# Reordering the last quarter of a sparse cross-attention and its filter kernel around one transfer queue

## The chip, the cores and the metric

The kernel runs on one core of a Trainium2 chip. The metric is the device time of one execution in microseconds; three runs of the kernel before gave a median of 782.62 us (781.31 to 782.62).

## What is computed

Three blocks with residuals: a cross-attention with a state-space filter and a feed-forward layer, a banded self-attention, and a mixture of 16 experts. The change lies in the first one. Cut to what matters:

```python
scores = einsum('bthd,bghd->bhtg', x_text @ Wq, x_vision @ Wk) / sqrt(DH)   # 4 batches, 4 heads, 128 x 2048
topv, topi = top_k(scores, 32); probs = softmax(topv)
attn_mean = (probs at topi, zero elsewhere).mean(heads)
c_t = einsum('btg,bgd->btd', attn_mean, x_vision @ Wv)
x = layernorm(x_text) * g_norm_in + b_norm_in
scale_in, shift_in = split(c_t @ W_film_in + b_film_in)
x = x * (1 + mod_gate * scale_in) + mod_gate * shift_in
K = 2 * real(einsum('dn,dnl->dl', dC, exp(dtA * arange(L))))      # the filter, 512 x 128
y = irfft(rfft(x) * rfft(K)) + x * D_skip
```

## The kernel before, in words

Every engine has its program written out by hand; the engines meet through named semaphores. The order on an engine is the order of the lines.

**The loop over heads.** 16 heads i (4 batches of 4) go through VectorE: chunk_maxima(i), masked(i - 2) (L990, which keeps the weights above the 32nd largest), threshold(i), and settle for each pair. ScalarE makes the exponentials (L618), POOL adds the four masked heads of a batch: add_head(1), (2), (3) of each batch are L429 and twice L434 (each in two halves). attended_rows(b) (TensorE L1243, from DS in TT) transposes the sum, ScalarE copies it to AT (L627), and context_rows(b) (L1319, 32 matmuls) multiplies it with the context CTX of the batch, which SP loads (load_ctx, L283). ScalarE copies the result to CC (L633 or L774), TensorE transposes it (attended), ScalarE copies it to CCT.

**The filter.** It is made in four quarters q beside the heads. ScalarE makes turns (L644, L652), VectorE whole(q) (L997, L998), POOL fractions(q) (L442, L444), ScalarE sines (L658, L659) and sizes (L666, L673), POOL magnitudes(q): L450, then two DMAs that swap the halves of the partitions (L453), then L455 and L456. powers(q) (L464 to L466) is three multiplications that need the swap; for q = 3 VectorE does them (last_powers, L1056 to L1058), ahead of masked(14) and masked(15). lags(q) on TensorE (L1338) and diagonal(q) on VectorE (L1004, L1006) follow. After diagonal(3) SP stores the filter (L359), waits, and loads it back transposed as KRAW; VectorE adds D_skip (L1095, semaphore kraw), TensorE transposes it (kt2_ps), ScalarE copies it to KTD, and three matmuls (L1444) make its spectra.

**After the heads.** TensorE makes c_t of the first three batches (L1427), ScalarE copies it to CTT (L763) and normalizes the text to XL (text_norm, L755). POOL multiplies and shifts XL: gains(b), L471 and L472. film_in(b) on TensorE (L1389), modulate(b) on VectorE (L1085 to L1089, semaphore x2), transform(b) on TensorE (L1412). modulate(b) first waits for gains(b).

TensorE stands in this order behind L1427: lags(3), film_in(0), transform(0), attended_rows(3), context_rows(3), KRAW transposes, attended(3), spectra, film_in(1). POOL at the end of the heads: magnitudes(3), gains(0), add_head(14), add_head(15), gains(1 to 3). VectorE: last_powers, masked(14), masked(15), diagonal(3), modulate(0), L1095. SP: Wv; both film biases (wait steps at 4, which POOL raises at the end of L456); the fourth context (waits cc_ps at 3, raised at the end of context_rows(2)); the four parts of W_film_out (masked at 14 and at 16); the store of the filter.

Of the kernel before, what the change touches and what calls it, by code (L numbers as in the profile page):

```python
# [10 lines left out]
P = 128  # L11
# [94 lines left out]
def build(nc, I, out, xrows, yrows, kdram):  # L106
# [3 lines left out]
    with ctx:  # L110
# [170 lines left out]
        def _(eng):  # L281
            def load(dst, src, sem):
                eng.dma_start(dst, src).then_inc(S_[sem], 16)  # L283
# [9 lines left out]
            def load_ctx(b):  # L293
                for k in range(GC):
                    load(CTX[:, 4 * k:4 * k + 4, :], ctxv[b, :, 4 * k:4 * k + 4, :], f"ld_ctx{k}")
# [46 lines left out]
            load(B_IN, I["b_in"].partition_broadcast(P), "ld_vin")  # L342
            eng.wait_ge(S_["s_ps"], GC * NPH)
            load(WV[:, :, :], I["Wv"].rearrange("(k p) n -> p k n", p=P), "ld_wv")
            eng.wait_ge(S_["steps"], 4)
            for v, a in ((BFI, "b_film_in"), (BFO, "b_film_out")):
                load(v.rearrange("p a b -> p (a b)"), I[a].partition_broadcast(P), "ld_bf")
            eng.wait_ge(S_["cc_ps"], 3)
            load_ctx(3)
            eng.wait_ge(S_["masked"], NT - 2)  # L350
            for k in range(2):
                load(WFO[k], I["W_film_out"][k * P:(k + 1) * P, :], "ld_wfo")
# [56 lines left out]
        def _(eng):  # L409
# [27 lines left out]
            def fractions(q):  # L437

                eng.wait_ge(S_["whole"], q + 1)
                if 1 <= q < 3:  # L440
                    eng.wait_ge(S_["masked"], XH * q + 1)
                eng.tensor_tensor(ZA, ZA, MA, ALU.subtract).then_inc(S_["frac"], 1)  # L442
                for half in (slice(0, LB // 2), slice(LB // 2, LB)):
                    last = eng.tensor_tensor(ZT[:, half, :], ZT[:, half, :], MGN[:, half, :], ALU.subtract)  # L444
                last.then_inc(S_["frac"], 1)

            def magnitudes(q):

                eng.wait_ge(S_["trig"], 2 * q + 1)
                eng.tensor_tensor(PM, ZA, MA, ALU.mult).then_inc(S_["pm"], 1)  # L450
                eng.wait_ge(S_["pm"], q + 1)
                for lo, hi in ((0, NST), (NST, 0)):
                    eng.dma_start(PW[hi:hi + NST], PM[lo:lo + NST]).then_inc(S_["swap"], 16)  # L453
                eng.wait_ge(S_["trig"], 2 * q + 2)
                eng.tensor_tensor(ZT[:, 0:LB // 2, :], ZT[:, 0:LB // 2, :], MGN[:, 0:LB // 2, :], ALU.mult)  # L455
                eng.tensor_tensor(ZT[:, LB // 2:LB, :], ZT[:, LB // 2:LB, :], MGN[:, LB // 2:LB, :], ALU.mult)\  # L456
                   .then_inc(S_["steps"], 1)

            def powers(q):

                eng.wait_ge(S_["masked"], XH * q + 3)
                eng.wait_ge(S_["swap"], 32 * (q + 1))
                a1, a2 = (v[:, q * P:(q + 1) * P].unsqueeze(2).broadcast_to([P, P, LA]) for v in (A1, A2))
                link(eng.tensor_tensor(PM, PM, a1, ALU.mult))  # L464
                link(eng.tensor_tensor(PW, PW, a2, ALU.mult))
                eng.tensor_tensor(PM, PM, PW, ALU.subtract).then_inc(S_["powers"], 1)  # L466

            def gains(b):

                eng.wait_ge(S_["xn"], b + 1)  # L470
                link(eng.tensor_tensor(XL[:, b, :], XL[:, b, :], G_IN, ALU.mult))  # L471
                eng.tensor_tensor(XL[:, b, :], XL[:, b, :], B_IN, ALU.add).then_inc(S_["xlg"], 1)  # L472
# [53 lines left out]
            for i in range(2, NT + 2):  # L526
                q, k = divmod(i, 4)
                if k == 0 and 1 <= q < 4:
                    powers(q - 1)
                if i == NT:  # L530
                    eng.wait_ge(S_["ld_vin"], 32)
                    gains(0)
                add_head(i - 2)
                if k == 2 and 1 <= q < 4:
                    fractions(q)
                if k == 3 and q < 4:
                    magnitudes(q)
            for b in range(1, B):
                gains(b)
            eng.wait_ge(S_["gate"], 4)  # L540
# [31 lines left out]
        def _(eng):  # L572
# [48 lines left out]
            def attended_rows(b, part):  # L621

                for k in part:
                    eng.wait_ge(S_["at_ps"], 4 * b + k + 1)
                    if b and k == 0:
                        eng.wait_ge(S_["cc_ps"], b)
                    eng.activation(AT[:, 4 * k:4 * k + 4, :], PS[:, 5 + k % 2, :]  # L627
                                   .rearrange("p (a b) -> p a b", b=P), ACT.Copy).then_inc(S_["at_sb"], 1)
# [121 lines left out]
                    if q >= 2:  # L750
                        attended(q - 2)

            def text_norm(b):

                eng.activation(XL[:, b, :], XT[:, b, :], ACT.Identity, bias=NB2[:, b:b + 1],  # L755
                               scale=RS2[:, b:b + 1]).then_inc(S_["xn"], 1)

            eng.wait_ge(S_["nb"], 1)
            eng.wait_ge(S_["masked"], NT - 3)
            text_norm(0)  # L760
            for k in range(KD):
                eng.wait_ge(S_["ct_ps"], k + 1)
                eng.activation(CTT[:, k, 0:3 * T], PS[:, k, 0:3 * T], ACT.Copy, scale=MG[:, 0:1])\  # L763
                   .then_inc(S_["ct_sb"], 1)
            for b in range(1, B):
                text_norm(b)
            eng.wait_ge(S_["ld_bf"], 32)
            for v in (BFI, BFO):
                eng.activation(v[:, 0, :], v[:, 0, :], ACT.Identity, bias=c("one"), scale=MG[:, 0:1])\
                   .then_inc(S_["gate"], 1)  # L770
                eng.activation(v[:, 1, :], v[:, 1, :], ACT.Copy, scale=MG[:, 0:1]).then_inc(S_["gate"], 1)
            attended_rows(3, range(4))
            eng.wait_ge(S_["cc_ps"], B)
            eng.activation(CC[:, :], PS[:, 6, 0:DV], ACT.Copy, scale=TM[:, 3:B]).then_inc(S_["cc_sb"], 1)  # L774
            eng.wait_ge(S_["kt2_ps"], 1)
            eng.activation(KTD[:, :], PS[:, 5, :], ACT.Copy).then_inc(S_["ktd"], 1)
            eng.wait_ge(S_["cct_ps"], B)
            eng.activation(CCT[:, :, 3 * T:B * T], PS[:, 6, 0:DV].rearrange("p (a b) -> p a b", b=P),
                           ACT.Copy).then_inc(S_["cct_sb"], 1)
            eng.wait_ge(S_["spec_ps"], 1)  # L780
            for dst, bank in ((KA, 4), (KP, 5), (KB, 7)):
                eng.activation(dst[:, :], PS[:, bank, :], ACT.Copy).then_inc(S_["spec"], 1)
# [456 lines left out]
        def _(eng):  # L1239
# [73 lines left out]
            def context_rows(b):  # L1313

                eng.wait_ge(S_["at_sb"], 4 * (b + 1))
                for g in range(GT):
                    if g % 4 == 0:
                        eng.wait_ge(S_[f"ld_ctx{g // 4}"], 16 * (b + 1))
                    last = mm(PS[:, 6, 0:DV], AT[:, g, :], CTX[:, g, :], start=g == 0, stop=g == GT - 1)  # L1319
                last.then_inc(S_["cc_ps"], 1)  # L1320
# [111 lines left out]
            lags(3)  # L1432
            film_in(0)
            transform(0)
            attended_rows(3, range(4))
            context_rows(3)
            eng.wait_ge(S_["kraw"], 1)
            for k in range(KD):
                last = tr(PS[:, 5, k * P:(k + 1) * P], KRAW[:, k, :])
            last.then_inc(S_["kt2_ps"], 1)  # L1440
            attended(3)
            eng.wait_ge(S_["ktd"], 1)
            for m, bank in (("fxa", 4), ("fkp", 5), ("fkb", 7)):
                last = mm(PS[:, bank, :], c(m), KTD[:, :], start=True, stop=True)  # L1444
            last.then_inc(S_["spec_ps"], 1)
            film_in(1)
            eng.wait_ge(S_["cct_sb"], B)
            eng.wait_ge(S_["spec"], 3)
# [316 lines left out]
```

## Time and profile before

| | |
|---|---|
| median of the runs | 782.62 us |
| the profiled execution | 782.62 us, span 780.8 us |
| busy: TensorE, VectorE, ScalarE, POOL | 681.5, 374.8, 273.1, 227.5 us |
| chain that ended last | PE 63%; DVE 16%; POOL 9%; ACT 6%; issue 3%; DMA 2% |

The busy shares are means over stages. Until about 265 us the heads run, with VectorE the busiest engine; after that TensorE is 90% busy and more nearly everywhere. The change touches only what happens before 310 us.

### The profile page before, as it was taken

What the parts mean: (1) busy time and instruction counts of PE and PEld (TensorE: products, weight loads), DVE (VectorE), ACT (ScalarE), POOL (GpSimd) and SP (SyncE); (2) the same over time, 40 slices, a digit from 0 to 9 for tenths busy, and PEclk for the clock granted to TensorE, in tenths of its full rate; (3) what the DMA queues carried; (4) which work ended last, traced back from release to release, by engine and by line L of the source; (5) the groups of instructions that cost most, each with busy time, mean ns of one, the idle gap of its engine ahead of it and who ended that gap; (6) DMA issues with size and microseconds to landing.
All of it is one profiled execution on the core that took longest, in us unless ns stands there. A gap on an engine that the chain in (4) does not pass through costs nothing.

```text
span 780.8 us, 10116 instructions
## 1 busy us (share of the span) xinstructions
PE 681.5 (87%) x3848; PEld 320.2 (41%) x3848; DVE 374.8 (48%) x1179; ACT 273.1 (35%) x580; POOL 227.5 (29%) x146
## 2 busy tenths in 40 slices
PE   4948659878478799999999999989799999999997
PEld 2314235334244354444444444545554333333343
DVE  5988879998997335561002341534662111001114
ACT  1867868879778110013120001545111001111010
POOL 2479767856957920000000000000140000000012
PEclk9976677868568899999999999999799999999999
DMA  9971320702704851006005014001958999999923
GB/s 289 292 280 40 107 82 7 263 1 83 281 0 161 264 222 40 1 0 216 0 7 209 0 39 177 1 1 47 384 199 303 389 375 346 372 373 369 382 80 126
DMA packets 63521, 132.94 MB, mean 170 GB/s; under 512 B 8368, under 2 KB 18544, under 8 KB 62960
## 3 DMA queue, kind: packets, MB, share of 16 engines
q1 hardware_dynamic: 59072, 122.91, 43.6%
q0 software_dynamic: 1920, 6.29, 2.8%
q10 hardware_dynamic: 2480, 3.08, 1.2%
q8 instruction: 30, 0.49, 0.3%
q14 instruction: 19, 0.16, 0.1%
HBM read 121.86 MB, written 8.32 MB: 167 GB/s over the span
## 4 chain that ended last, share of the span: by engine, by line
PE 63%; DVE 16%; POOL 9%; ACT 6%; issue 3%; DMA 2%; ACTq 0%; DVEq 0%; POOLq 0%
PE PS L1675 8%; PE PS L1650 7%; PE PS L1471 7%; PE PS L1491 7%; PE PS L1389 6%; PE PS L1243 4%; DVE KA L949 4%; PE PS L1508 4%; PE PS L1670 4%; PE PS L1655 4%; DVE AR L990 2%; PE PS L1505 2%; POOL TT L434 2%; PE PS L1319 1%; DVE V L958 1%
## 5 line engine op out<-in xcount | busy, mean ns | idle before, releaser
L415 POOL TENSOR_TENSOR RS<-VE,CST 128x1 f32<-128x1 f32 (+1 forms) x18 | 11.2, 621 | 268.7 <-DVE VE L912 266.4
L1276 PE MATMUL PS<-AR,WK 128*128 128x512 f32 x96 | 54.7, 726 | 17.3 <-DMA AR<-in_ctxT 17.3
L949 DVE MAX8 KA<-AR 128x8 f32<-128x64 f32 x512 | 66.4, 210 | 2.4 <-issue 2.0
L1214 DVE COPY AR<-PS 128x512 f32<-128x512 f32 (+1 forms) x9 | 5.9, 668 | 124.3 <-PE PS L1243 124.3
L1675 PE MATMUL PS<-AR,TT 128*32 128x512 f32 x512 | 60.3, 593 | 1.5 <-issue 1.4
L567 POOL DMA_INDIRECT AR<-expert_rows,SLU x8 | 8.3, 1034 | 181.0 <-DMA expert_rows<-XT 178.9
L1650 PE MATMUL PS<-AR 128*32 128x512 f32 x512 | 57.9, 594 | 0.9 <-ACT AR L863 0.6
L1471 PE MATMUL PS<-TT,AR 128*128 128x512 f32 (+2 forms) x144 | 55.5, 546 | 3.3 <-ACT TT L791 3.3
L1293 PE MATMUL PS<-AR,QT 32*128 32x512 f32 x128 | 43.3, 759 | 16.8 <-ACT AR L600 15.9
L1389 PE MATMUL PS<-AR 128*128 128x512 f32 x128 | 56.1, 594 | 0.3 <-DVE XT L1115 0.3
L1491 PE MATMUL PS<-AR 128*128 128x512 f32 x128 | 55.5, 593 | 0.9 <-ACT AR L800 0.9
L1319 PE MATMUL PS<-AR 128*128 128x384 f32 x128 | 49.6, 553 | 2.7 <-ACT AR L627 2.7
L1124 DVE TENSOR_TENSOR XT<-XT,PS 128x512 f32<-128x512 f32 x4 | 2.7, 687 | 86.6 <-PE PS L1491 86.6
L1276 PEld LDWEIGHTS PS<-AR,WK 128*128 128x128 f32 x96 | 21.5, 234 | 46.0 <-issue 37.7
L871 ACT ACTIVATE CCT<-PS 128x512 f32<-128x512 f32 x8 | 4.8, 597 | 101.1 <-PE PS L1655 101.1
L600 ACT ACTIVATE AR<-PS 128x512 f32<-128x512 f32 x64 | 34.3, 598 | 13.9 <-PE PS L1297 11.2
L1471 PEld LDWEIGHTS PS<-TT,AR 128*128 128x128 f32 x144 | 25.9, 190 | 31.9 <-issue 28.2
L1319 PEld LDWEIGHTS PS<-AR 128*128 128x128 f32 x128 | 27.6, 219 | 23.7 <-issue 6.6
L1491 PEld LDWEIGHTS PS<-AR 128*128 128x128 f32 x128 | 24.1, 190 | 30.8 <-issue 30.8
L1389 PEld LDWEIGHTS PS<-AR 128*128 128x128 f32 x128 | 24.1, 190 | 30.3 <-issue 30.2
L1675 PEld LDWEIGHTS PS<-AR,TT 128*32 128x32 f32 x512 | 17.4, 110 | 39.5 <-issue 38.2
L1650 PEld LDWEIGHTS PS<-AR 128*32 128x32 f32 x512 | 16.3, 110 | 36.6 <-issue 36.5
(290 smaller groups left out, 1205.7 us busy)
## 6 DMA issues: line engine op xcount, KB each, us to landing
AR<-in_w SPq DMA_DIRECT2D x32, 2048.0 KB, 12.4
AR<-in_ctxT SPq DMA_DIRECT2D x16, 768.0 KB, 8.1
AR<-in_ctx SPq DMA_DIRECT2D x16, 768.0 KB, 7.9
AR<-in_W SPq DMA_DIRECT2D x2, 4096.0 KB, 12.9
token_rows<-AR SPq DMA_DIRECT2D x1, 2560.0 KB, 11.0
X<-in_x SPq DMA_DIRECT2D x2, 1024.0 KB, 5.5
AR<-AR POOLq DMA_DIRECT2D x8, 256.0 KB, 3.4
AR<-in_W_film_in SPq DMA_DIRECT2D x4, 512.0 KB, 11.4
```

The source lines that it names most:

```text
L600: eng.activation(SC[i % NSC][:, k * 512:(k + 1) * 512], PS[:, 2 * (k % 2) + j, :], ACT.Copy)\
L949: last = eng.max(CAND[0][:, n, :], s[:, n * G // NCH:(n + 1) * G // NCH])
L1243: return eng.transpose(dst, src, c("ident", rows)[:, 0:rows])
L1276: last = mm(PS[:, 4 + n % 2, :], WK[:, j, :], CXT[slot][:, j, :], start=j == 0, stop=j == KV - 1)
L1293: mm(PS[:, 2 * (k % 2) + j, :], QT[r, t], KT[b % 2][r, cols], start=True, stop=False)
L1319: last = mm(PS[:, 6, 0:DV], AT[:, g, :], CTX[:, g, :], start=g == 0, stop=g == GT - 1)
L1389: last = mm(PS[:, bank + j, :], CTT[:, k, b * T:(b + 1) * T], w[k][:, j * D:(j + 1) * D], start=k == 0, stop=k == KD - 1)
L1471: last = mm(PS[:, f % 8, lo * T:hi * T], W1[:, k, f * P:(f + 1) * P], TT[:, k, lo * T:hi * T], start=k == 0, stop=k == KD - 1)
L1491: last = mm(PS[:, b, :], GEL[:, f, b * T:(b + 1) * T], W2[:, f, :], start=f == 0, stop=f == HID // P - 1)
L1508: last = mm(PS[:, PROJ_BANK[n], :], WTR[:, "qk".index(a), k, u * P:(u + 1) * P], TT[:, k, :], start=k == 0, stop=k == KD - 1)
L1650: mm(PS[32 * q:32 * q + 32, 4 + j, :], XET[:, k, at_:at_ + 32], w[:, x, k, 512 * j:512 * j + 512], start=k == 0, stop=k == KD - 1)
L1675: last = mm(PS[32 * q:32 * q + 32, m % 2, :], HT[:, f, 32 * q:32 * q + 32], w[:, q // 2, f, :], start=f == 0, stop=f == F // P - 1)
```

## The change

Seven edits of order; the arithmetic is the same.

- SP issues the fourth context ahead of the film biases.
- POOL: fractions(q) waits for masked also at q = 3; powers(q) doesn't wait for masked; gains(0) stands behind add_head(14) instead of ahead of it.
- ScalarE: all four text_norm stand behind the four CTT copies, which wait for masked at 12; the KTD copy stands ahead of the AT copies; the CC copy and the CCT copy follow those directly.
- TensorE: the KRAW transposes and the wait for KTD stand ahead of attended_rows(3); the spectra stand ahead of attended(3).

```diff
             load(WV[:, :, :], I["Wv"].rearrange("(k p) n -> p k n", p=P), "ld_wv")
+            eng.wait_ge(S_["cc_ps"], 3)
+            load_ctx(3)
             eng.wait_ge(S_["steps"], 4)
             for v, a in ((BFI, "b_film_in"), (BFO, "b_film_out")):
                 load(v.rearrange("p a b -> p (a b)"), I[a].partition_broadcast(P), "ld_bf")
-            eng.wait_ge(S_["cc_ps"], 3)
-            load_ctx(3)
             eng.wait_ge(S_["masked"], NT - 2)
...
                 eng.wait_ge(S_["whole"], q + 1)
-                if 1 <= q < 3:
+                if q:
                     eng.wait_ge(S_["masked"], XH * q + 1)
...
             def powers(q):

-                eng.wait_ge(S_["masked"], XH * q + 3)
                 eng.wait_ge(S_["swap"], 32 * (q + 1))
...
-                if i == NT:
-                    eng.wait_ge(S_["ld_vin"], 32)
-                    gains(0)
                 add_head(i - 2)
...
+                if i == NT:
+                    eng.wait_ge(S_["ld_vin"], 32)
+                    gains(0)
...
-            eng.wait_ge(S_["nb"], 1)
-            eng.wait_ge(S_["masked"], NT - 3)
-            text_norm(0)
+            eng.wait_ge(S_["masked"], NT - 4)
             for k in range(KD):
                 eng.wait_ge(S_["ct_ps"], k + 1)
...
-            for b in range(1, B):
-                text_norm(b)
+            eng.wait_ge(S_["nb"], 1)
+            eng.wait_ge(S_["masked"], NT - 3)
+            for b in range(B):
+                eng.activation(XL[:, b, :], XT[:, b, :], ACT.Identity, bias=NB2[:, b:b + 1],
+                               scale=RS2[:, b:b + 1]).then_inc(S_["xn"], 1)
...
-            attended_rows(3, range(4))
-            eng.wait_ge(S_["cc_ps"], B)
-            eng.activation(CC[:, :], PS[:, 6, 0:DV], ACT.Copy, scale=TM[:, 3:B]).then_inc(S_["cc_sb"], 1)
             eng.wait_ge(S_["kt2_ps"], 1)
             eng.activation(KTD[:, :], PS[:, 5, :], ACT.Copy).then_inc(S_["ktd"], 1)
-            eng.wait_ge(S_["cct_ps"], B)
-            eng.activation(CCT[:, :, 3 * T:B * T], PS[:, 6, 0:DV].rearrange("p (a b) -> p a b", b=P),
-                           ACT.Copy).then_inc(S_["cct_sb"], 1)
+            attended_rows(3, range(4))
+            attended(3)
             eng.wait_ge(S_["spec_ps"], 1)
...
             transform(0)
-            attended_rows(3, range(4))
-            context_rows(3)
             eng.wait_ge(S_["kraw"], 1)
             for k in range(KD):
                 last = tr(PS[:, 5, k * P:(k + 1) * P], KRAW[:, k, :])
             last.then_inc(S_["kt2_ps"], 1)
-            attended(3)
             eng.wait_ge(S_["ktd"], 1)
+            attended_rows(3, range(4))
+            context_rows(3)
             for m, bank in (("fxa", 4), ("fkp", 5), ("fkb", 7)):
                 last = mm(PS[:, bank, :], c(m), KTD[:, :], start=True, stop=True)
             last.then_inc(S_["spec_ps"], 1)
+            attended(3)
             film_in(1)
```

The lines of the changed kernel are some nine lower than those of the kernel before from here on. What stands in a row on TensorE from transform(0) (L1412 before, L1403 now) to film_in(1) (L1389, L1380), first before:

```order
L1412 MATMUL PS<-AR,CST 128x512 [waits yf,x2]
...
L1243 MATMUL PS<-CST,TT 128x128 [waits cct_sb,kt_sb,added]
...
L1319 MATMUL PS<-AR 128x384 [waits ld_ctx0,at_sb]
...
L1243 MATMUL PS<-CST,QT 128x128 [waits kraw]
...
L1243 MATMUL PS<-CST,CC 128x128 [waits cc_sb]
...
L1444 MATMUL PS<-KA,CST 128x512 [waits ktd]
```

and now:

```order
L1403 MATMUL PS<-AR,CST 128x512 [waits yf,x2]
...
L1234 MATMUL PS<-CST,QT 128x128 [waits kraw]
...
L1234 MATMUL PS<-CST,TT 128x128 [waits kt_sb,cct_sb,added,ktd]
...
L1310 MATMUL PS<-AR 128x384 [waits ld_ctx0,at_sb]
...
L1434 MATMUL PS<-KA,CST 128x512 x3
L1234 MATMUL PS<-CST,CC 128x128 [waits cc_sb]
```

The transposes of KRAW (in QT) and the wait for ktd moved ahead of those of the attention rows (TT); the CC transposes moved behind the spectra.

On POOL, from the end of magnitudes(3) (L455, L456) on, first before, where L471 and L472 are gains(0) and the L434 rows add_head(14) and add_head(15):

```order
L456 TENSOR_TENSOR AR<-AR 128x1024
L471 TENSOR_TENSOR AR<-AR 128x512 [waits xn,ld_vin]
L472 TENSOR_TENSOR AR<-AR 128x512 [waits pool_chain]
L434 TENSOR_TENSOR TT<-TT,AR 128x1024 [waits added,masked]
L434 TENSOR_TENSOR TT<-TT,AR 128x1024
L434 TENSOR_TENSOR TT<-TT,X 128x1024 [waits added,masked]
```

and now:

```order
L456 TENSOR_TENSOR AR<-AR 128x1024
L434 TENSOR_TENSOR TT<-TT,AR 128x1024 [waits added,masked]
L434 TENSOR_TENSOR TT<-TT,AR 128x1024
L470 TENSOR_TENSOR AR<-AR 128x512 [waits xn,ld_vin]
L471 TENSOR_TENSOR AR<-AR 128x512 [waits pool_chain]
L434 TENSOR_TENSOR TT<-TT,X 128x1024 [waits added,masked]
```

gains(0) moved from ahead of both additions to between them.

## Rows read from the trace of the kernel before

**Rows 1.** The chain that ended last: start us, us, engine, tile, line
```profile
239.69 3.64 DMA AR<-AR
...
243.35 2.64 DVE AR L1056
...
246.01 1.24 DVE AR L1057
...
247.27 2.17 DVE AR L1058
249.44 3.30 DVE AR L990
...
252.81 7.16 POOL TT L434 x2
...
265.06 3.61 PE PS L1243 x16
...
269.34 10.60 PE PS L1319 x32
...
279.96 0.59 ACT CC L774
...
302.06 1.72 PE PS L1412 x4
```

**Rows 2.** POOL's timeline: start us, us, line, out<-in, count [idle <-releaser]
```profile
218.84 4.39 POOL L442 TENSOR_TENSOR AR<-AR 128x1024 f32<-128x1024 f32 x1 [5.62 <-DVE AR L998]
...
242.54 2.35 POOL L456 TENSOR_TENSOR AR<-AR 128x1024 f32<-128x1024 f32 x1
...
248.44 2.14 POOL L472 TENSOR_TENSOR AR<-AR 128x512 f32<-128x512 f32 x1
...
264.97 1.26 POOL L471 TENSOR_TENSOR AR<-AR 128x512 f32<-128x512 f32 x1
```

**Rows 3.** VectorE's timeline, with masked(12), modulate(0) and the filter's L1095
```profile
218.67 2.35 DVE L990 SCALAR_TENSOR_TENSOR AR<-AR,V 128x2048 f32<-128x2048 f32 x1
...
256.23 0.68 DVE L1085 TENSOR_TENSOR AR<-PS,AR 128x512 f32<-128x512 f32 x1
...
258.82 1.68 DVE L1089 TENSOR_TENSOR AR<-AR 128x512 f32<-128x512 f32 x1
271.67 1.07 DVE L1095 TENSOR_TENSOR QT<-QT,DSK 128x4 f32<-128x4 f32 x1 [11.16 <-DMA QT<-s4d_kernel]
```

**Rows 4.** DMAs: issues in SP's timeline, times to landing of lines and transfers
```profile
245.76 3.64 SPq L283 DMA_DIRECT2D AR<-in_ctx  x4
...
256.34 0.38 SPq L359 DMA_DIRECT2D s4d_kernel<-KP  x1
...
L453 POOL DMA_DIRECT2D AR<-AR x8: 524/556/792, 82.1 to 239.7; - x8
...
DMA to landing us min/median/max: 2.9/3.4/4.1
...
L898 ACTq DMA_DIRECT2D expert_rows<-XT x14: 461/548/1272, 611.3 to 753.0; - x14
...
DMA to landing us min/median/max: 2.2/6.4/7.9
...
s4d_kernel<-KP SPq DMA_DIRECT2D x1, 256.0 KB, 12.3
QT<-s4d_kernel SPq DMA_DIRECT2D x1, 256.0 KB, 3.0
```

**Rows 5.** TensorE's timeline, and two stretches (PE, PEld, DVE, ACT, POOL, PEclk, DMA share, GB/s)
```profile
223.78 11.63 PE L1319 MATMUL PS<-AR 128*128 128x384 f32 x30
...
250.86 7.13 PE L1389 MATMUL PS<-AR 128*128 128x512 f32 x16
...
248.00:262.00 14.00, 11.43 (x89) 5.48 (x88) 12.06 (x9) 5.91 (x9) 11.55 (x5) 0.98 1.04 388
...
266.00:268.00 2.00, 2.00 (x11) 1.62 (x10) 0.00 (x0) 1.19 (x2) 1.92 (x3) 0.50 0.09 5
```

More of the change, by code:

```diff
@@ L751, in _ @@
                         attended(q - 2)
-            def text_norm(b):
-                eng.activation(XL[:, b, :], XT[:, b, :], ACT.Identity, bias=NB2[:, b:b + 1],
-                               scale=RS2[:, b:b + 1]).then_inc(S_["xn"], 1)
-            eng.wait_ge(S_["nb"], 1)
-            eng.wait_ge(S_["masked"], NT - 3)
-            text_norm(0)
+            eng.wait_ge(S_["masked"], NT - 4)
             for k in range(KD):
```

## The prediction

> **What bounds the kernel now.** I read the chain that ended last first, in order of time, and only its stretch from 231 to 284 us, since every edit lies at or before it. It goes: the POOL DMAs that swap partition halves for the last quarter (239.69, 3.64 us), the three multiplications of last_powers on VectorE, masked(14), add_head(14) and add_head(15) on POOL, then TensorE: 16 transposes, 32 matmuls of context_rows(3), a gap of 0.65 us, which is the CC copy's 0.59 and two signals, and from there one dense run of TensorE [rows 1]. Whatever moves the 265.06 at which attended_rows(3) starts moves the end, since TensorE has only short gaps afterwards.
>
> Next, the timelines of the engines beside it. Two things set durations there. **First**, POOL and VectorE block each other, instruction by instruction, where both work on SBUF tensors with two inputs. POOL's L442 at 218.84 took 4.39 us since masked(12) had started at 218.67 for 2.35. L1056 took 2.64 us, waiting for the L456 that ends at 244.89. L1058 took 2.17 against 1.24 for L1057, masked(14) 3.30, and POOL's L472 2.14 against 1.26 for a free gain step. L1089 took 1.68 where its siblings take 0.68, because half of add_head(14) was running. L1085, which reads PSUM, took 0.68 in the middle of that half: it is not blocked [rows 1 to 3]. **Second**, SP's queue: the fourth context (3 MB) is issued at 245.76, so it and both film loads stand ahead of the store of the filter at 256.34, which lands 12.3 us later; a load of 3.0 us brings it back and VectorE's L1095 follows at 271.67 [rows 3, 4]. In today's order nobody feels that, because context_rows(3) runs until 279.94.
>
> **The edits, one by one.**
>
> powers(0..2) without their wait on masked: POOL is blocked there by masked(6) and masked(10) anyway, as L442 is by masked(12), and VectorE is already queueing for the port when POOL's L456 ends. I take nothing (bounds: 0.1 gained each, or one POOL instruction like L456, 2.35, lost each if POOL got in first). In the rows a waiting VectorE instruction gets in between two POOL ones (L1056 to L472), so I stay at nothing.
>
> fractions(3) with a wait for masked(12): it now starts at 221.05 instead of being blocked until then, so its end slips by 0.2 us. sines, sizes, attended(2), exponentials on ScalarE slip by 0.2; masked(14) is released by the powers, not by them. Nothing.
>
> Text norms behind the four CTT copies: film_in(0) gets its copies as they come, the norms end near 254. The first gain step isn't reached before 258.9 (below). Nothing.
>
> **ctx(3) ahead of the film biases.** Its only wait, cc_ps at 3, is met when the L1319 group ends at 235.41 [rows 5], so 3 MB start flowing at about 236.5 and fill the DMA engines (388 GB/s when full, as between 248 and 262 [rows 5]) until about 245. The swaps are issued at 239.13 to 240.2 and in the trace of before found the engines empty. Now they share. The eight swap DMAs of before land in 2.9 to 4.1 us; the 128 KB stores of ScalarE, which run beside weight loads, take 6.4 us at the median and 2.2 when alone [rows 4]. So the delay is between 0.5 (4.1 against 3.6) and 4.2 us; I take 3, since the load is in full flow for the whole time of the swaps, as it is for those stores. This is on the chain. (The Trainium skill, DMA: Bandwidth & Descriptors, Queues, rings and completion order, says that each DMA engine goes round its queues packet by packet. By that the swap's data would get about half of the engines, an estimate of 3 us more; no row shows a swap under a full load.)
>
> **gains(0) behind add_head(14).** This empties POOL beside last_powers and masked(14): L1056 1.2 instead of 2.64 (if the swap lands after 244.89), L1058 1.2 instead of 2.17, masked(14) 2.3 instead of 3.30. Swap at 243.35 + 3 = 246.35; powers 3 x 1.23 to 250.05; masked(14) to 252.35 against 252.74. So two opposite terms nearly cancel. With no swap delay it would be 250.6.
> Then add_head(14) on POOL: 7.16 less the 0.7 of L1086, which got in between its halves and doesn't stand there now, = 6.5, from 252.4 to 258.9. Now the gain steps, 2 x 1.3, to 261.5. Only then may modulate(0) start on VectorE: L1085 takes 0.7 to 262.2, L1086 is blocked by the first half of add_head(15) (2.35, like L456, to 263.85) to 264.55, L1088 to 265.25, L1089 blocked by the second half to 267.6. **x2 comes at 267.6 instead of 260.50.** add_head(15) ends near 267, against 265.01.
>
> **The filter's transposes ahead of attended_rows(3).** TensorE stands in order: film_in(0), 7.13 us from 250.86 before [rows 5], starts behind lags(3) and so behind the powers, at most 1 us later, and is done by 259; then transform(0) waits for x2, then the KRAW transposes, the KTD copy, and only then attended_rows(3). transform(0) takes 1.72 us at full clock [rows 1]. Before, the granted clock stood at 0.50 in the stretch that ends at 268 [rows 5]; now TensorE is idle from 259 to 267.6, so 3.4 us, to 271.0. The four transposes 0.6 to 1.0 (a quarter of the 16 that took 3.61 at the low clock, or less), to 271.8; the KTD copy on ScalarE 0.6, like that of CC, 272.45 with its signals. attended_rows(3) starts 7.4 us later than at 265.06. Its stretch to context_rows was 4.28 us at the low clock; if the clock has risen during transform(0) each group of four transposes is 0.45 shorter and the copies between them are not, about 1.1 in all (an estimate). So context_rows(3) ends 6.3 to 7.4 us after 279.94.
> Is KRAW there? The store was issued 3.6 us after masked(14) ended (252.74, 256.34), so now at 255.95. Before, 6 MB stood ahead of it, which at 388 GB/s from 246 are through by 262.2, and it landed 6.4 later. Now only the last two film loads do (1 MB, issued at masked(15)'s end, 254.65, through by 258.4): it lands at 264.8, the load at 267.8, L1095 by 269 behind a POOL gain. TensorE needs it at 271.0: 2 us of slack. With the old 12.3 it would be 268.4, 271.4, 272: about 1 us later.
>
> **What it gains.** At the end of context_rows(3) the three spectrum matmuls need only KTD, so they fill the 0.65 us in which TensorE waited for CC [rows 1]; the CC transposes follow with CC long ready. The KRAW transposes filled that gap before and cost nothing. The spectra's copies stand behind the CCT copy, as before, and VectorE has film_in(1) to hide them. So 0.65 gained, and nothing is late behind it.
>
> **Sum**, against the profiled run's own 782.62 (span 780.8 and 1.8 around it, which is also the median): +6.3 to 7.4, -0.65, makes +5.6 to +6.7; I take 788.8.
>
> **Rivals.**
> The swap isn't slowed. Then masked(14) ends at 250.6 and everything is 1.75 earlier: 787.0. For it: the swaps' second one at 4.1 is the worst seen. 12%.
> VectorE isn't blocked by add_head(15): x2 at 264.3 after 3 us of swap delay; the filter's load (267.8) and L1095 become last, transposes at 268, attended_rows at 269.3, 4.3 late: 786. Against it: L1089's 1.68. 8%. (The Trainium skill, SBUF — State Buffer, SBUF: two separate sides, states an exclusive lock held for the whole instruction; by that rule this rival is out, and the rows agree.)
> The filter's round trip is last: the store still takes 12 us or the swap delay adds to it: 790 to 791.5. 12%.
> It ends on the other side: the swap unslowed, VectorE unblocked, the filter back by 264, so that attended_rows(3) is released by add_head(15), at 250.65 + 6.5 + 2.6 + 4.7 = 264.5, at the full clock: -0.6, -1.1 and -0.65 make 780.3. It decides where transform(0), the transposes and KTD are done by 264.5; x2 alone can't be before 250.65 + 6.5 + 2.6 + 2.8 = 262.5, so it needs three misses at once. 3%. Partly so, attended_rows at 266 to 267: 782 to 784, no change. 5%.
> The main case: 60%.
>
> **Chances and range.** A change within 0.2% (1.6 us) is about what a measurement of this kernel can't tell from none. Faster 0.03, same 0.05, slower 0.92. The main case with swap delays of 0.5 to 5 us reaches from 787 to 790.8; with the two nearer rivals and the late filter the range is 785.5 to 791.5.
>
> **What would show it.** In the new profile: ctx(3) issued near 235.5 and the last swap landing later than 244; L1056 and L1058 at 1.2 and masked(14) at 2.3, ending near 252.4; the first gain steps near 259; L1086 and L1089 well over 1 us each; transform(0) starting near 267.6 released by VectorE, with TensorE idle for some 8 us before it; attended_rows(3) after a KTD copy, near 272; spectrum matmuls directly behind context_rows(3). It is wrong if add_head(15) or the load of KRAW is what TensorE waits for last, or if the stretches before 230 us have moved by over 0.5.

## The result and the profile after

| | before | changed |
|---|---|---|
| median of 4 runs | 782.38 us (781.31 to 782.62) | 795.0 us (792.85 to 796.74) |
| ratio, 95% interval | | 1.0163 [1.0135, 1.0191], or +12.7 us |
| the profiled execution | 782.62 us | 796.36 us, span 794.6 us |

The forecast was 788.8 us, its range 785.5 to 791.5. The direction was right; the time lies outside the range, and the loss is twice the one forecast.

The chain that ended last in the profile of the changed kernel, in order of time (start us, us, engine, tile, line). It answers to [rows 1]:

```profile
236.90 4.73 POOL TT L429 x2
...
249.99 8.94 issue
...
258.96 6.69 POOL TT L434 x2
265.65 1.22 POOL AR L470
...
273.86 3.78 PE PS L1403 x4
277.64 0.87 PE PS L1234 x4
...
278.53 0.61 ACT KA L768
...
279.18 3.79 PE PS L1234 x16
...
283.64 10.59 PE PS L1310 x32
...
297.13 6.87 PE PS L1380 x16
```

The new links are those foreseen: the first gain step (L470, L471) and the four steps of modulate(0) (L1076 to L1080, among VectorE's rows below) stand between add_head(14) and TensorE, and the KTD copy (L768) stands ahead of attended_rows(3). The "issue" of 8.94 us is POOL waiting for masked(14), so the swap and last_powers lie in it. film_in(1) begins at 297.13 instead of 283.93, 13.2 us later. At the end of the kernel the distance is 13.8 us (spans of 794.6 and 780.8).

VectorE's timeline of the changed kernel (start us, us, line, operation, out<-in, count, idle and releaser), to be read beside [rows 3] and the last_powers of [rows 1]:

```profile
141.12 5.02 DVE L981 SCALAR_TENSOR_TENSOR AR<-AR,V 128x2048 f32<-128x2048 f32 x1 [0.61 <-ACT AR L617]
...
252.88 1.23 DVE L1047 TENSOR_TENSOR AR<-AR 128x1024 f32<-128x1024 f32 x1 [8.26 <-DMA AR<-AR]
...
256.54 2.34 DVE L981 SCALAR_TENSOR_TENSOR AR<-AR,V 128x2048 f32<-128x2048 f32 x1
...
268.30 0.69 DVE L1076 TENSOR_TENSOR AR<-PS,AR 128x512 f32<-128x512 f32 x1 [5.83 <-POOL AR L471]
...
271.81 1.99 DVE L1080 TENSOR_TENSOR AR<-AR 128x512 f32<-128x512 f32 x1
```

The first of these rows is masked(6); masked(10), at 195.24, took 5.01.

POOL beside the first of these rows, in the changed kernel:

```profile
139.70 2.36 POOL L456 TENSOR_TENSOR AR<-AR 128x1024 f32<-128x1024 f32 x1
142.02 1.96 POOL L463 TENSOR_TENSOR AR<-AR 128x1024 f32<-128x1024 f32 x1
```

The DMAs, which answer to [rows 4]: issues in SP's timeline of the changed kernel:

```profile
240.37 2.46 SPq L283 DMA_DIRECT2D AR<-in_ctx  x4
...
262.50 0.38 SPq L359 DMA_DIRECT2D s4d_kernel<-KP  x1
```

and the landings of POOL's swaps and of the filter (line, KB, times from issue to landing in us):

```profile
L453 POOL DMA_DIRECT2D AR<-AR x8: 524/555/792, 82.3 to 244.8; - x8
...
DMA to landing us min/median/max: 2.9/3.7/8.1
...
s4d_kernel<-KP SPq DMA_DIRECT2D x1, 256.0 KB, 6.6
```

Two stretches of the changed kernel (us, then busy time and count of PE, PEld, DVE, ACT, POOL, then PEclk, DMA share, GB/s), which answer to the last of [rows 5]:

```profile
276.00:280.00 4.00, 3.31 (x10) 1.77 (x10) 0.00 (x0) 0.60 (x1) 3.92 (x4) 0.50 0.40 156
280.00:284.00 4.00, 3.31 (x15) 2.48 (x14) 0.00 (x0) 2.39 (x4) 3.92 (x5) 0.58 0.00 0
```

Where the 13.2 us came from, by these rows:

| stretch | before | changed | adds |
|---|---|---|---|
| up to the start of masked(4) | 114.41 | 115.53 | 1.1 |
| two masked steps, 141 and 195 us | 3.08, 3.09 | 5.02, 5.01 | 3.9 |
| rest up to the addition that masked(13) releases (L429) | 231.80 | 236.90 | 0.1 |
| the slowest swap | 3.6 | 8.1 | 4.5 |
| rest up to the end of masked(14): POOL no longer blocks | 252.74 | 258.88 | -3.5 |
| end of masked(14) to x2 | 7.76 | 14.92 | 7.2 |
| x2 to the start of attended_rows(3) | 4.6 | 5.4 | 0.8 |
| attended_rows(3) to context_rows(3) | 4.28 | 4.46 | 0.2 |
| end of context_rows(3) to film_in(1) | 3.99 | 2.90 | -1.1 |

The 1.1 us of the first line lie ahead of powers(1). powers(0) ran as it did before (1.96, 3.89 and 2.35 us against 1.97, 3.89 and 2.34), so it is a difference between two executions rather than the change. Masked(4) starts anywhere from 113.6 to 116.6 us in the profiles of the runs below, whatever their edit, and the runs of the kernel before alone spread over 779.3 to 785.7 us in the sessions below. So from here on verdicts rest on ratios with their interval, and single profiles only show where the time sits.

### The profile page after: what moved, and what is told of

The parts are those of the page before. It is cut to its first block, busy times and chain, and to the rows that moved or that the text cites. A ratio compares the mean times of both kernels' runs of the same rounds, so it can differ in the third digit from the quotient of the medians.

```text
span 794.6 us, 10116 instructions
## 1 busy us (share of the span) xinstructions
PE 680.5 (86%) x3848; PEld 320.2 (40%) x3848; DVE 377.6 (48%) x1179; ACT 272.2 (34%) x580; POOL 224.0 (28%) x146
## 3 DMA queue, kind: packets, MB, share of 16 engines
q10 hardware_dynamic: 2480, 3.08, 1.2%
## 4 chain that ended last, share of the span: by engine, by line
PE 64%; DVE 16%; ACT 9%; POOL 4%; issue 3%; DMA 2%; ACTq 0%; DVEq 0%; POOLq 0%
PE PS L1666 7%; PE PS L1641 7%; PE PS L1462 7%; PE PS L1482 7%; PE PS L1380 6%; PE PS L1234 5%; DVE KA L940 4%; PE PS L1499 4%; PE PS L1661 4%; PE PS L1646 3%; DVE AR L981 2%; PE PS L1284 2%; PE PS L1496 2%; DVE V L949 1%; PE PS L1310 1%
## 5 line engine op out<-in xcount | busy, mean ns | idle before, releaser
L1284 PE MATMUL PS<-AR,QT 32*128 32x512 f32 x128 | 45.7, 800 | 26.5 <-ACT AR L599 23.2
L1380 PE MATMUL PS<-AR 128*128 128x512 f32 x128 | 56.1, 594 | 0.3 <-DVE XT L1106 0.3
L1310 PEld LDWEIGHTS PS<-AR 128*128 128x128 f32 x128 | 27.1, 215 | 23.4 <-issue 5.8
L1380 PEld LDWEIGHTS PS<-AR 128*128 128x128 f32 x128 | 24.0, 190 | 29.9 <-issue 29.8
L1284 PEld LDWEIGHTS PS<-AR,QT 32*128 32x128 f32 x128 | 14.6, 234 | 44.2 <-issue 38.7
## 6 DMA issues: line engine op xcount, KB each, us to landing
token_rows<-AR SPq DMA_DIRECT2D x1, 2560.0 KB, 10.6
```

What stands on the lines that cost most here:

```text
L1284: mm(PS[:, 2 * (k % 2) + j, :], QT[r, t], KT[b % 2][r, cols], start=True, stop=False)
L1380: last = mm(PS[:, bank + j, :], CTT[:, k, b * T:(b + 1) * T], w[k][:, j * D:(j + 1) * D], start=k == 0, stop=k == KD - 1)
```

## The experiments

Each kernel starts either from the kernel before (b_, n_) or from the changed one (a_). Each is compared with runs of the kernel before from its own session. None leaves out or alters any computation. Two of the edits have no run of their own, the wait of fractions(3) and the place of the text norms. The profile of the changed kernel shows no cost of theirs: 0.1 us in the third line of the table, and the norms end at 258.40 us, 7.2 us before the first gain step starts.

### The powers' wait, alone and given back

b_powers, from before, and a_powers_wait, from the changed kernel, which puts the same line back:

```diff
             def powers(q):

-                eng.wait_ge(S_["masked"], XH * q + 3)
                 eng.wait_ge(S_["swap"], 32 * (q + 1))
```

> The kernel before, with only the wait of powers(q) for masked taken away. Port theory: at q = 1 and q = 2 POOL's first multiplication follows L456 without a gap and takes the shared port ahead of the waiting masked(6) and masked(10); each of these takes 5.0 us instead of 3.1, nothing gives it back, so +3.9 us, about 786.3. Rival (the changed kernel's 5.1 us at 231 us come from elsewhere, such as the start): masked(6) and masked(10) stay at 3.1 and the time at 782.4 within 0.5.

> The changed kernel with the wait of powers(q) for masked put back. Port theory: masked(6) and masked(10) back at 3.1 us and 3.9 us earlier from there on, about 791.1. Rival: no change from 795.0.

b_powers: 785.29 us against 781.21, ratio 1.0043 [1.0025, 1.0061], or +3.4 us (2.0 to 4.8). a_powers_wait: 1.0100 [1.007, 1.013] against 1.0163 for the whole change, some 5 us less with intervals of some 2 us on both. VectorE's timeline of b_powers:

```profile
140.94 5.03 DVE L989 SCALAR_TENSOR_TENSOR AR<-AR,V 128x2048 f32<-128x2048 f32 x1 [0.65 <-ACT AR L617]
```

The second one, at 195.07, took 5.02. In a_powers_wait the first is back at 3.11. So this one line costs 1.9 us at each of two places on VectorE, which is the busiest engine there, and nothing absorbs it. "Port" stands here, as in the prediction, for the access to SBUF that POOL and VectorE don't get at the same time, as the held instructions show. The theory of a lost port gave +3.9 and holds within the interval; the rival, no change, is out. It is the largest thing that the prediction missed.

That a_powers_wait gives back more than 3.9 has a second source in its profile. TensorE's timeline of a_powers_wait:

```profile
272.85 0.60 PE L1235 MATMUL PS<-CST,QT 128*128 128x128 f32 x4
274.14 1.09 PE L1235 MATMUL PS<-CST,TT 128*128 128x128 f32 x8 [0.69 <-ACT KA L769]
...
277.31 10.59 PE L1311 MATMUL PS<-AR 128*128 128x384 f32 x32 [0.69 <-ACT AR L627]
```

TensorE runs the order of the changed kernel here, but the granted clock is back at 1.00 from 274 us on, and attended_rows(3) to context_rows(3) takes 3.2 us instead of 4.46.

### Why POOL got in: a wait that costs no time

b_powers_gap, from before:

```diff
             def powers(q):

-                eng.wait_ge(S_["masked"], XH * q + 3)
+                eng.wait_ge(S_["steps"], q + 1)
                 eng.wait_ge(S_["swap"], 32 * (q + 1))
```

POOL itself raises steps at the end of L456, so the wait is for POOL's own last instruction. Masked isn't waited for, as in b_powers.

> The kernel before, with the wait of powers(q) for masked replaced by a wait for POOL's own L456 (semaphore steps), which is always met 0.1 us after that instruction's end. What it tells apart: whether masked(6) loses the port because powers follows L456 without a gap, or because the multiplications stand there at all. Gap theory: the waiting masked(6) and masked(10) get in as soon as L456 ends, both take 3.1 us again, no change from the kernel before (within 0.5 us). Rival: they take 5.0 as without any wait, +3.9 us.

782.96 us against 783.22, 1.0003 [0.9982, 1.0024]. POOL's timeline of b_powers_gap:

```profile
139.39 2.35 POOL L456 TENSOR_TENSOR AR<-AR 128x1024 f32<-128x1024 f32 x1
141.81 3.91 POOL L464 TENSOR_TENSOR AR<-AR 128x1024 f32<-128x1024 f32 x1
```

and VectorE's:

```profile
140.80 3.09 DVE L990 SCALAR_TENSOR_TENSOR AR<-AR,V 128x2048 f32<-128x2048 f32 x1 [0.62 <-ACT AR L618]
```

L456 ends at 141.74 and L464 begins at 141.81. In that 0.07 us the waiting masked step gets in, and now POOL is the one that is held (3.91 instead of 1.96). The gap theory (no change) holds and the rival (+3.9) is out. In the changed kernel the same instruction begins at 142.02 while L456 is recorded until 142.06, and VectorE waits through both. It gets in behind L463, where the next POOL instruction (L464, which waits for L463) begins at 144.06, 0.08 us after L463's end, and is held for 3.91 us. So for these instructions it isn't their order that costs but that POOL leaves no gap.

A missing gap isn't enough by itself. In the kernel before, masked(7) waits beside the first half of add_head(6) (L434), whose second half follows with no gap (149.56 to 151.94, then from 151.91 on), and it gets in. POOL's and VectorE's timelines:

```profile
149.56 6.75 POOL L434 TENSOR_TENSOR TT<-TT,AR 128x1024 f32<-128x1024 f32 x2
```

```profile
151.43 2.67 DVE L990 SCALAR_TENSOR_TENSOR X<-AR,V,X 128x2048 f32<-128x2048 f32 x1
```

Over all fourteen profiles, where a VectorE instruction on SBUF tensors was waiting when one POOL TENSOR_TENSOR ended and the next followed within 0.3 us: with a gap (0.08 to 0.14 us) VectorE got in all 60 times; without one it was kept out 11 times, always behind L455 or L456, and got in 37 times, 36 of them behind L434. What tells these apart stays open.

### The fourth context, ahead of the biases or behind

b_ctx, from before; a_ctx_late moves the same two lines back in the changed kernel:

```diff
+            eng.wait_ge(S_["cc_ps"], 3)
+            load_ctx(3)
             eng.wait_ge(S_["steps"], 4)
...
-            eng.wait_ge(S_["cc_ps"], 3)
-            load_ctx(3)
             eng.wait_ge(S_["masked"], NT - 2)
```

> The kernel before, with only the fourth context issued ahead of the film biases. Theory: the swap lands 4.4 us later, but gains(0) then runs while VectorE waits and L456 is over, so L1056, L1058 and masked(14) take 1.2, 1.2 and 2.3 us; masked(14) ends 1.1 us later and the end moves by 1.1, about 783.5. Rival: the whole delay of 4.4 arrives, about 786.8; or the swap isn't slowed here, 780.5.

> The changed kernel with the fourth context issued behind the film biases again. The swaps land 4.4 us sooner and masked(14) ends 3.1 sooner (L456 holds last_powers for the rest). First theory: the store of the filter then stands behind 6 MB again, lands near 14 us after its issue, KRAW comes near 277 and TensorE's KRAW transposes wait for it, so only 0.6 us are gained, about 794.4. Rival: the filter is early enough whatever the queue, x2 is last, and all of the 3.1 us arrive, about 791.9.

b_ctx: 784.21 us against 781.25, 1.0039 [1.0023, 1.0055], or +3.0, more than expected. Here gains(0) still stands ahead of the additions, and the late swap puts last_powers beside it. VectorE's timeline of b_ctx:

```profile
247.75 2.09 DVE L1056 TENSOR_TENSOR AR<-AR 128x1024 f32<-128x1024 f32 x1 [7.52 <-DMA AR<-AR]
```

L1057 took 2.17, where both take 1.2 alone. Masked(14) ends at 255.57, 25.5 us after masked(13) starts, against 23.4 before: 2.1 us lost where 1.1 had been expected. The last swap landed in 7.3 us. What TensorE waits for ahead of attended_rows(3) is no longer add_head(15), though: lags(3) and film_in(0) wait for the late powers, modulate(0) for film_in(0), and transform(0) ends at 268.29, when attended_rows(3) starts. From the chain that ended last in b_ctx:

```profile
265.71 2.58 PE PS L1412 x4
```

a_ctx_late: 793.71 us against 781.21, 1.0148 [1.0119, 1.0178]; the interval overlaps that of the whole change. Its swap lands in 3.6 us again, and nothing comes of it, as its chain that ended last shows:

```profile
258.44 14.32 DMA s4d_kernel<-KP
...
276.11 1.13 PE PS L1234 x4
...
282.37 12.33 PE PS L1310 x32
```

The store of the filter stands behind 6 MB, as it does in the kernel before, and takes 14.3 us (12.3 there [rows 4]), and now TensorE waits for it, as the first theory had it. Beside that, context_rows(3) took 12.33 us instead of 10.59, at a granted clock of 0.50 until 285.9 us, so part of the loss in this profile is the clock's. So the two edits only exchange one late transfer for another: with the context early the swap lands late, with it late the filter's store does.

### The filter's order alone

b_kraw, from before, only the filter's part of the change (the KTD copy on ScalarE is moved with it, as in the change):

```diff
             transform(0)
-            attended_rows(3, range(4))
-            context_rows(3)
             eng.wait_ge(S_["kraw"], 1)
...
             last.then_inc(S_["kt2_ps"], 1)
-            attended(3)
             eng.wait_ge(S_["ktd"], 1)
+            attended_rows(3, range(4))
+            context_rows(3)
...
             last.then_inc(S_["spec_ps"], 1)
+            attended(3)
             film_in(1)
```

> The kernel before with only the filter's edit: KRAW transposes, KTD wait and KTD copy ahead of attended_rows(3), spectra ahead of the CC transposes. The store of the filter still stands behind 6 MB. Theory: KRAW is ready at 272.7 only, attended_rows(3) starts near 274.2 instead of 265.1, and 1.1 us are gained behind context_rows(3): +8.0, about 789.2. Rival (the filter edit alone is harmless, what costs is the rest of the change): 781.2 or less.

790.91 us against 783.34, 1.0105 [1.008, 1.0131], or +8.2, as expected. Its profiled execution was already 2.1 us behind that of the kernel before at masked(13). The chain of b_kraw:

```profile
258.48 12.12 DMA s4d_kernel<-KP
...
275.51 0.69 PE PS L1239 x2
```

The edit turns a transfer that nobody felt [rows 4] into the one that holds attended_rows(3) until 275.51.

a_kraw_back undoes this part in the changed kernel, except that the spectra stay ahead of attended(3).

> The changed kernel with the KRAW transposes and the KTD copy behind context_rows(3) again, the CC transposes still behind the spectra. Theory: x2 decides, not KRAW: attended_rows(3) starts at the end of transform(0), 1.6 us sooner, and about 1.1 are lost behind context_rows(3) (transposes and KTD copy in the open): 0.5 gained, 794.5. Rival (waiting for KRAW is what costs): over 4 us gained.

790.84 us against 781.25, 1.0131 [1.0097, 1.0164], or +10.2, 2.5 less than the whole change though with overlapping intervals; only 0.5 had been expected. TensorE's timeline of a_kraw_back:

```profile
273.40 3.42 PE L1403 MATMUL PS<-AR,CST 128*128 128x512 f32 x4 [8.87 <-DVE AR L1080]
276.66 1.04 PE L1234 MATMUL PS<-CST,TT 128*128 128x128 f32 x8
...
279.78 10.59 PE L1310 MATMUL PS<-AR 128*128 128x384 f32 x32 [0.69 <-ACT AR L626]
```

and its stretch from 276:

```profile
276.00:280.00 4.00, 3.06 (x19) 2.09 (x18) 0.00 (x0) 2.17 (x4) 3.84 (x4) 0.96 0.32 125
```

The KRAW transposes and the KTD copy are off the path (1.75 us between 277.43 and 279.18 in the changed kernel), which was foreseen, as was the return of part of it behind context_rows(3) (1.4 us). Not foreseen: attended_rows(3) to context_rows(3) takes 3.1 us at a granted clock of 0.96 (2.4 GHz nearly throughout) where the changed kernel took 4.5 at 0.50 and 0.58 (1.2 GHz for most of it). The order on TensorE doesn't explain this: a_powers_wait has the order of the changed kernel, with the same 8.9 us of idle time ahead of transform(0) and transform(0) at the low clock, and takes 3.2 us. So some 1.3 us of what either run gives back is the clock's, and what held the clock down longer in the changed kernel stays open.

### gains(0), ahead of add_head(14) or behind

b_gains, from before; a_gains_first is its reverse in the changed kernel:

```diff
-                if i == NT:
-                    eng.wait_ge(S_["ld_vin"], 32)
-                    gains(0)
                 add_head(i - 2)
...
+                if i == NT:
+                    eng.wait_ge(S_["ld_vin"], 32)
+                    gains(0)
             for b in range(1, B):
```

> The kernel before, with only gains(0) moved between add_head(14) and add_head(15). Theory: masked(14) ends 2 us sooner (250.6), but x2 comes at 265.9 instead of 260.5 since modulate(0) starts late and is blocked twice by add_head(15); transform(0) runs at the low clock and attended_rows(3) starts at 269.3 instead of 265.1: +4.2, about 786.6. Rival (add_head(15) still decides): it starts at 264.5, 781.8.

> The changed kernel with gains(0) ahead of add_head(14) again. It then runs while VectorE waits for the swap and blocks nobody. Theory (x2 decides): modulate(0) follows diagonal(3) at once, x2 comes about 7 us sooner, KRAW (lands at 272) becomes last, attended_rows(3) starts about 4.9 us sooner, about 790.1. Rival (KRAW or add_head(15) decides already): attended_rows(3) moves by less than 1.5 us and the time stays above 793.5.

b_gains: 785.11 us against 781.25, 1.0043 [1.0028, 1.0058], or +3.4. VectorE's timeline of b_gains:

```profile
260.95 0.69 DVE L1085 TENSOR_TENSOR AR<-PS,AR 128x512 f32<-128x512 f32 x1 [5.85 <-POOL AR L472]
261.68 2.03 DVE L1086 TENSOR_TENSOR AR<-AR 128x512 f32<-128x512 f32 x1
...
264.47 1.99 DVE L1089 TENSOR_TENSOR AR<-AR 128x512 f32<-128x512 f32 x1
```

Modulate(0) waits for the gain steps and is then held twice, by the two halves of add_head(15), as forecast. a_gains_first: 1.0108 [1.0078, 1.0138], 4 us below the whole change and as expected. Its chain passes through the swap (8.58 us in this run), masked(14), and then the filter: 

```profile
243.46 8.58 DMA AR<-AR
...
263.58 6.69 DMA s4d_kernel<-KP
...
274.89 3.64 PE PS L1234 x16
```

The four single edits, +3.4, +3.0, +8.2 and +3.4, sum to 18, against 12.7 for the whole. Two things in the rows speak for why: TensorE waits for the later of x2 and the filter, not for both after one another, and with the context early the store of the filter lands in 6.6 us instead of 12.1.

### Two orders that don't help, and one that does

n_rows_first, from before: gains(0) behind add_head(15), and on TensorE transform(0) last.

```diff
             film_in(0)
-            transform(0)
             attended_rows(3, range(4))
...
             last.then_inc(S_["kt2_ps"], 1)
+            transform(0)
             attended(3)
```

> A new order on the kernel before: gains(0) behind add_head(15) (so POOL leaves last_powers and masked(14) alone and goes from one addition to the next), and on TensorE attended_rows(3), context_rows(3) and the KRAW transposes ahead of transform(0). Theory: masked(14) ends at 250.6, attended_rows(3) starts at 262.0 instead of 265.1, context_rows(3) ends at 276.8, transform(0) now lies on the path but fills the gap of the CC copy; film_in(1) starts 1.7 us sooner, 780.7. Rival (the same waits turn up elsewhere, such as film_in(1) waiting for modulate(0)): 782.4 or more.

782.55 us against 781.25, 1.0004 [0.9987, 1.0022]. attended_rows(3) does start 1.9 us earlier (3.1 had been expected), but with TensorE idle for 4.4 us ahead of it. Its timeline and one stretch:

```profile
263.13 3.77 PE L1241 MATMUL PS<-CST,TT 128*128 128x128 f32 x16 [4.44 <-POOL TT L434]
267.59 12.99 PE L1317 MATMUL PS<-AR 128*128 128x384 f32 x32 [0.69 <-ACT AR L625]
```

```profile
268.00:272.00 4.00, 4.00 (x7) 2.11 (x7) 1.07 (x2) 0.00 (x0) 3.92 (x4) 0.50 0.38 112
```

context_rows(3) takes 12.99 us for the same 32 matmuls that took 10.60 [rows 1], since its first four us or more run at 0.50. The gain is given back there, and the rival, no gain, holds.

n_kraw_mid, from before: the KRAW transposes stand between the third and the last quarter of context_rows(3), and the spectra ahead of attended(3).

```diff
                 for g in range(GT):
+                    if between and g == 12:
+                        between()
...
-            context_rows(3)
-            eng.wait_ge(S_["kraw"], 1)
...
+            context_rows(3, filter_columns)
             eng.wait_ge(S_["ktd"], 1)
...
             last.then_inc(S_["spec_ps"], 1)
+            attended(3)
             film_in(1)
```

> The kernel before with the KRAW transposes put between the third and the last quarter of context_rows(3), the KTD copy behind them and the spectra ahead of the CC transposes. Theory: by then (275) KRAW is there; the four transposes cost 0.6 us in the open, and the gap and the CC transposes' order give back 1.1: 0.5 gained, 780.7. Rival: KRAW comes later than the third quarter's end and TensorE waits: 782 or more.

781.94 us against 783.34, 0.9990 [0.9976, 1.0004]: not to be told from no change, nor from the 0.5 us expected.

n_dve_gain is n_kraw_mid with gains(0) on VectorE while it waits for the swap; text_norm(0) goes into ScalarE's gap in attended(2).

```diff
                 if i == NT:
+                    eng.wait_ge(S_["ld_vin"], 32)
+                    eng.wait_ge(S_["xn"], 1)
+                    link(tt(XL[:, 0, :], XL[:, 0, :], G_IN, mul))
+                    tt(XL[:, 0, :], XL[:, 0, :], B_IN, add).then_inc(S_["xlg"], 1)
                     last_powers()
```

> The same with gains(0) on VectorE, in its idle time while the swap is under way, and text_norm(0) ahead of it, while ScalarE waits for the CC transposes. Theory: POOL leaves last_powers and masked(14) alone, masked(14) ends 2 us sooner and x2 still comes before add_head(15) ends: attended_rows(3) 2.5 us sooner, in all 3 us, 778.2. Rival (the clock takes it back, as where transform(0) had been moved away: context_rows(3) 2.4 us longer): 780.5 or more.

780.86 us against 783.34, 0.9966 [0.9953, 0.9980]: faster than both kernels, by 2.7 us against the one before (the 3 us expected lie inside the interval). VectorE's timeline of n_dve_gain:

```profile
239.50 5.22 DVE L1068 TENSOR_TENSOR AR<-AR 128x512 f32<-128x512 f32 x1
...
248.29 2.34 DVE L985 SCALAR_TENSOR_TENSOR AR<-AR,V 128x2048 f32<-128x2048 f32 x1
```

and POOL's:

```profile
239.48 2.37 POOL L455 TENSOR_TENSOR AR<-AR 128x1024 f32<-128x1024 f32 x1
241.79 2.37 POOL L456 TENSOR_TENSOR AR<-AR 128x1024 f32<-128x1024 f32 x1
```

last_powers begins later than before (244.64 against 243.35), but it and masked(14) run unblocked, so masked(14) ends at 250.63 instead of 252.74; 0.8 of these 2.1 us were there already at masked(13), whose start fell at 228.62 in this execution and at 229.37 in that of the kernel before. The last gain step, 0.7 us when free, takes 5.22: it is held through two POOL instructions that follow each other without a gap, the same effect as with the powers. Counted from masked(13), attended_rows(3) starts 1.3 us sooner, where 2.5 had been expected. A part of the gain is the clock's. TensorE's timeline of n_dve_gain:

```profile
262.98 1.09 PE L1242 MATMUL PS<-CST,TT 128*128 128x128 f32 x8 [0.22 <-POOL TT L434]
...
266.15 8.01 PE L1320 MATMUL PS<-AR 128*128 128x384 f32 x24 [0.69 <-ACT AR L625]
```

attended_rows(3) to context_rows(3) takes 3.2 us at a granted clock of 1.00, where the kernel before took 4.28 at 0.50 for most of it [rows 5]. So the rival, that the clock takes the gain back, is out; the theory hadn't counted on the clock giving 1.1 us. What keeps it up here wasn't tried.

## Why the prediction was wrong, step by step

**The failed step: "powers(0..2) without their wait on masked ... I take nothing".** The argument was that VectorE is already queueing for the port when L456 ends, and that "in the rows a waiting VectorE instruction gets in between two POOL ones (L1056 to L472)". The queueing was right; the row was the wrong one. L472 waits for POOL's own earlier instruction, and L471 for ScalarE, so there are gaps between POOL's instructions there (1.90 and 0.08 us). L463 follows L456 without one. Measured: 5.02 and 5.01 us instead of 3.08 and 3.09, +3.9 in the profile and +3.4 (2.0 to 4.8) by the ratio of b_powers. The bound, 2.35 us each, was named and holds 1.93, but the range left it out for two powers together (4.7). b_powers_gap shows that for this pair of instructions a gap of 0.07 us is enough. The prediction had named a sign of this: stretches ahead of 230 us that move by over 0.5. Masked(13), which started at 229.37, starts at 234.47.

**Mis-sized: the delay of the swap.** Taken 3 us, with 4.2 as its upper end by the rows; measured 8.1 against 3.6, so 4.5. The last swap took 7.3 to 8.6 us in the runs with the context early (b_ctx the least, a_gains_first the most) and 3.6 in a_ctx_late. The mechanism held (the swap is slow where the context is in flow), and the row of ScalarE's stores, 2.2 alone and 6.4 at the median beside a load, was the right one to look at: it said 4.2. The Trainium skill, DMA: Bandwidth & Descriptors, Queues, rings and completion order, has the engines go round their queues packet by packet. The estimate of 3 us by it was too low; no run here shows how the packets alternated.

**Mis-sized: the clock.** The main case took a value between "low through attended_rows(3)" and "risen". The granted clock stayed at 0.50 to 280 us and was 0.58 from there to 284, so the worse end held in this execution: attended_rows(3) to context_rows(3) 4.46 us, and transform(0) 3.78 where 3.4 stood. The other end, 3.0 to 3.2 us, is what a_powers_wait, a_kraw_back and b_gains show; what decides between the two stays open. Beside this the transposes took 0.9 to 1.1 us, in the upper part of their 0.6 to 1.0 or just above it. Together some 1.2 us over the middle of the sum.

**Right, with their sizes:** last_powers and masked(14) unblocked (1.23, 1.22, 1.22 and 2.34 us); the order add_head(14), two gain steps, modulate(0), and its two blocked steps (2.03 and 1.99), which make 14.9 us from masked(14) to x2 (15.2 forecast); nobody waiting for KRAW, whose store landed in 6.6 us; transform(0) released by VectorE after 8.9 us of idle TensorE. (One row was read loosely: L1085 ran beside the first half of add_head(14) and L1089 beside the second, not both beside the same. The conclusion stands.) By the reversal of each part, the gains' place is worth about 4 us of the total, and the powers' wait about 5, of which the profile puts some 1.3 down to the clock.

**Right, a little larger:** behind context_rows(3) 1.1 us were gained where 0.65 stood.

**Sum.** Forecast +6.2. Add 3.9 for the powers, 1.5 for the swap, 1.2 for the clock and the transposes; take off 0.3 for the way from masked(14) to x2 and 0.4 for the tail: +12.1. The profile has 13.2, of which 1.1 lie in its first 115 us, and the ratio of the runs says +12.7. Without the powers' part the time lies inside the range: a_powers_wait took 789.41 us, and would stay inside with the 1.3 us that the clock gave it.

**The rivals.** A swap that isn't slowed: out (8.1 us). VectorE unblocked by add_head(15): out (2.03 and 1.99 us, b_gains too). The Trainium skill, SBUF — State Buffer, SBUF: two separate sides, states an exclusive lock, and the trace agrees with it here in that one engine at a time gets through (2.03 and 1.99 us). The filter's round trip last: not in the changed kernel, yet only by its other parts being later; it is what TensorE waits for in a_ctx_late, a_gains_first and b_kraw. The other side and no change: out by far.

## What to carry to other kernels

A wait that looks redundant may be what opens a gap in which another engine gets a shared port. Before removing one, look at whether the instruction after it would follow its predecessor without a break, and who is queueing then (with some pairs of instructions the break made no difference here, so try it); a wait for the engine's own last instruction gave the same protection here at no cost. Price a step by the row with the same neighbours, gap or no gap, not by the row with the same names. And a transfer behind a long queue costs nothing only while nobody waits for it: move its consumer and its queue together, and see what the queue then slows.

## What the runs showed of the hardware

- POOL instructions on SBUF that follow one another without a gap kept a VectorE instruction with two SBUF inputs out although it had been waiting since before the first of them ended: 5.02 us through the rest of L456 and all of L463, 5.22 us through L455 and L456. A gap of 0.07 us let it in (3.09), as did every gap of 0.08 to 0.14 us in the profiles.
- This isn't the whole rule. The two halves of add_head (L434) follow one another as closely, and VectorE gets in between them: in the kernel before masked(7) got in between those of add_head(6) (2.67 us), and a multiplication of modulate(0) in the middle of the 7.16 us of add_head(14) [rows 1]. What tells these pairs apart wasn't tried and stays open.
- The same 32 matmuls took 12.99 us instead of 10.6 in n_rows_first, where TensorE had been idle for 4.4 us ahead of the transposes before them and the granted clock stood at 0.50 until 272 us. The start that came 1.9 us sooner was paid back by 2.4 us there. In a_ctx_late, where TensorE had waited 2.5 us for the filter, they took 12.33. And the same order of work on TensorE was followed by the low clock in the changed kernel and by the high one in a_powers_wait (4.46 and 3.2 us from attended_rows(3) to context_rows(3)): a single profile doesn't price an order by its clock.
